# Four buffers for the high parts of the soft experts' first weights

## The edit

The high parts get four buffers: two in `split_w` as before, and two in a new tensor `soft_high`, 3072 numbers on each partition. GpSimd's wait for `up` of the expert two before is gone, so it splits an expert's weights once they have landed and the split before is issued. The number of operations and their sizes stay.

```diff
+SOFT_HIGH = 3072
...
         inb = sb("inb", 128, 6)
+        soft_high = sb("soft_high", 128, SOFT_HIGH)
+        soft_high_at = nc.sbuf_base - 4 * SOFT_HIGH
         wrouter = sb("wrouter", 128, 2, 17)
...
-        w1_hi = [parts(f"soft_w1_high{i}", split_at, 2 * HID * i, 2 * HID, DH + 1).rearrange(halves, a=2) for i in range(2)]
+        w1_hi = [parts(f"soft_w1_high{i}", at, 2 * HID * (i % 2), 2 * HID, DH + 1).rearrange(halves, a=2)
+                 for i, at in enumerate((split_at, split_at, soft_high_at, soft_high_at))]
...
-                        pe.matmul(o, x_hi[:, k, :], w1_hi[q % 2][:, k, cols], start=k == 0, stop=False)
+                        pe.matmul(o, x_hi[:, k, :], w1_hi[q][:, k, cols], start=k == 0, stop=False)
                         pe.matmul(o, x_hi[:, k, :], w1_lo[q][:, k, cols], start=False, stop=False)
-                        m = pe.matmul(o, x_lo[:, k, :], w1_hi[q % 2][:, k, cols], start=False, stop=k == 1)
+                        m = pe.matmul(o, x_lo[:, k, :], w1_hi[q][:, k, cols], start=False, stop=k == 1)
...
                 pool.wait_ge(soft_loaded[e], 48)
-                if e >= 2:
-                    pool.wait_ge(SS["xw_mm"], e - 1)
-                pool.tensor_copy(w1_hi[e % 2], soft_w[e][0]).then_inc(SS["w_split"], 1)
+                pool.tensor_copy(w1_hi[e], soft_w[e][0]).then_inc(SS["w_split"], 1)
                 pool.wait_ge(SS["w_split"], 2 * e + 1)
-                pool.tensor_tensor(w1_lo[e], soft_w[e][0], w1_hi[e % 2], ALU.subtract).then_inc(SS["w_split"], 1)
+                pool.tensor_tensor(w1_lo[e], soft_w[e][0], w1_hi[e], ALU.subtract).then_inc(SS["w_split"], 1)
```

## The computation

```python
h = h + _L1_ffn_ref(_layernorm(h), ...)         # eight experts, top 1
h = h + _L2_attn_ref(_layernorm(h), ...)        # 12 heads of 64
h = h + _L2_ffn_ref(_layernorm(h), ...)         # soft experts
...
def _L2_ffn_ref(x, phi, w1, b1, w2, b2):
    logits = jnp.einsum('bnd,esd->bnes', x, phi)
    B, N, E, S = logits.shape                   # E = 4 experts, S = 256 slots
    dispatch = jax.nn.softmax(logits, axis=1)
    combine = jax.nn.softmax(logits.reshape(B, N, E * S), axis=-1).reshape(B, N, E, S)
    slots = jnp.einsum('bnd,bnes->besd', x, dispatch)
    h = jax.nn.gelu(jnp.einsum('besd,edh->besh', slots, w1) + b1[None, :, None, :])
    y = jnp.einsum('besh,ehd->besd', h, w2) + b2[None, :, None, :]
    return jnp.einsum('besd,bnes->bnd', y, combine)
```

## The kernel as it stood

| | |
|---|---|
| time, median of 3 runs | 248.31 us (247.91 to 250.64) |
| the profiled execution | 249.21 us, span 247.4 us on the slowest core |
| spans of the 8 cores | 243.4 to 247.4 us |
| TensorE matmul, busy | 231.7 us (94%) |
| VectorE, busy | 121.1 us (49%) |
| ScalarE, busy | 99.5 us (40%) |
| GpSimd, busy | 57.4 us (23%) |
| the four copies of line 1408 | 5.8 us, 1462 ns each |
| the four subtractions of line 1410 | 14.5 us, 3614 ns each |

### One profiled run, no edit

The page is one execution under the profiler, slowest core; times in us unless marked ns, Lnnn a source line. Parts: engine busy times, 40 slices in busy tenths (PEclk is TensorE's granted clock), DMA queues, the critical chain, the costliest instruction groups (busy, mean ns, idle before and its releaser), DMA issues.

```text
span 247.4 us, 4630 instructions; the slowest of 8 cores (243.4 to 247.4 us)
## 1 busy us (share of the span) xinstructions
PE 231.7 (94%) x1851; PEld 179.7 (73%) x1867; DVE 121.1 (49%) x339; ACT 99.5 (40%) x195; POOL 57.4 (23%) x76
## 2 busy tenths in 40 slices
PE   7998899799989999999999998889999899899994
PEld 3786657388868799999595756785967557669993
DVE  2858758612782531312416349796153343454632
ACT  3633245173086520102425357785244222572112
POOL 5998912600000400069000006270000010000000
PEclk9999999999759999999999999999999999999998
DMA  6999999995000595599896094000000000000000
GB/s 135 262 255 232 241 380 310 340 323 213 3 0 3 133 249 131 137 269 268 222 267 185 1 265 164 3 0 0 3 0 3 0 3 0 3 0 3 0 3 13
DMA packets 9766, 31.03 MB, mean 125 GB/s; under 512 B 1792, under 2 KB 3116, under 8 KB 9520
## 3 DMA queue, kind: packets, MB, share of 16 engines
q1 hardware_dynamic: 9600, 30.14, 43.5%
q10 hardware_dynamic: 144, 0.59, 0.7%
HBM read 30.64 MB, written 0.08 MB: 124 GB/s over the span
## 4 chain that ended last, share of the span: by engine, by line
PE 75%; DVE 13%; ACT 3%; DMA 3%; issue 2%; SPq 1%; DVEq 0%; ACTq 0%
PE ps L1099 9%; PE ps L1119 9%; PE ps L183 7%; PE ps L1104 6%; PE ps L759 5%; PE ps L1328 5%; PE ps L1348 4%; DMA early<-in_pl_w 3%; PE ps L784 3%; PE ps L559 2%; PE ps L1317 2%; PE ps L795 2%; DVE early L402 2%; PE ps L1318 2%; PE ps L1285 1%
## 5 line engine op out<-in xcount | busy, mean ns | idle before, releaser
L183 PE MATMUL ps<-idle 128*128 128x512 bf16 x175 | 46.8, 395 | 2.5 <-POOL idle L1638 1.3
L183 PEld LDWEIGHTS ps<-idle 128*128 128x128 bf16 x191 | 19.3, 103 | 18.4 <-issue 3.2
L178 ACT ACT_TABLE_LOAD x21 | 26.9, 1283 | 1.1 <-PEq L1854 0.7
L1132 ACT ACTIVATE early<-ps 128x408 f32<-128x408 f32 (+2 forms) x18 | 7.6, 423 | 41.7 <-PE ps L1104 41.6
L1191 DVE TENSOR_TENSOR ht<-early,ps 128x408 f32<-128x408 f32 (+2 forms) x18 | 8.5, 471 | 30.9 <-ACT early L1132 30.1
L1099 PE MATMUL ps<-xm,big_w 128*128 128x102 f32 (+1 forms) x192 | 22.5, 267 | 0.0
L1099 PEld LDWEIGHTS ps<-xm,big_w 128*128 128x128 f32 (+1 forms) x192 | 22.0, 182 | 0.1
L1119 PE MATMUL ps<-big_w,ht 128*128 128x192 f32 (+1 forms) x96 | 19.7, 343 | 0.0
L1408 POOL CAST soft_w_high<-big_w 97x1536 fp32r<-97x1536 f32 x4 | 5.8, 1462 | 59.3 <-PE ps L1306 37.7
L1119 PEld LDWEIGHTS ps<-big_w,ht 128*128 128x128 f32 (+1 forms) x96 | 15.2, 189 | 1.8 <-DVE ht L1191 0.3
L384 POOL TENSOR_SCALAR early<-ident,vec 96x96 f32<-96x96 f32 x27 | 14.3, 549 | 2.1 <-DMA ident<-in_ident 2.1
(11 more groups left out here) (252 smaller groups left out, 412.8 us busy)
## 6 DMA issues: line engine op xcount, KB each, us to landing
big_w<-in_m_up SPq DMA_DIRECT2D x8, 768.0 KB, 20.4
big_w<-in_soft_w SPq DMA_DIRECT2D x8, 576.0 KB
big_w<-in_m_down SPq DMA_DIRECT2D x8, 384.0 KB, 21.2
big_w<-in_m_up SPq DMA_DIRECT2D x8, 288.0 KB, 5.9
attn_w<-in_a_k SPq DMA_DIRECT2D x2, 576.0 KB, 12.1
big_w<-in_m_down SPq DMA_DIRECT2D x8, 144.0 KB, 7.2
attn_w<-in_m_shared_up SPq DMA_DIRECT2D x1, 1152.0 KB, 8.1
rows<-in_rows SPq DMA_DIRECT2D x1, 872.5 KB
```

The costliest lines, as they stand in the source:

```text
L178: act.activation(warm[:, c:c + 1], eps[:, :], fn)
L183: pe.matmul(ps[:, bank, :], idle[:, 0:128], idle, start=True, stop=True)
```

## Timing with the edit

Change in run time: +2.9%.

| | before | after |
|---|---|---|
| time, median of 7 runs | 249.34 us (247.91 to 250.64) | 256.42 us (255.51 to 264.73) |
| ratio of the times | | 1.029, 95% interval 1.0254 to 1.0326 |
| the profiled execution | 249.21 us, span 247.4 us | 264.73 us, span 262.9 us |
| spans of the 8 cores | 243.4 to 247.4 us | 248.9 to 254.3 us, core 7 262.9 us |
| TensorE matmul, busy | 231.7 us | 242.2 us |

The kernel became 2.9% slower. That one is the profiled execution, and its core 7 lost more than in the other runs, so the lines of after are read on core 6, the core that the rows of before come from.

A forecast was written before the change was run, and what follows sets the result against it. It took TensorE as the main engine, with the chain of waits in the norm running through VectorE. Its terms, +2.3 +2.7 -1.0 = +4.0 us, gave 252.3 us, range 249.2 to 255.3.

The forecast's parts named there:

- The splits shorten no wait and only move GpSimd's busy time.: Soft experts: no TensorE wait names GpSimd, so four buffers only shift when GpSimd is busy in SBUF, which VectorE feels.
- The soft stage gives back 1.0 us.: Dispatch weights, line 1504, before the first hidden matmuls: without GpSimd's copy beside them some 1.0 us comes back.
- The moved splits meet the norm and hold up the residual add by 2.3 us and the normalization by 2.7 us.: Norm, lines 1225 and 503: add waits until 122.2 us, +2.3; normalization meets the fourth expert's split, +0.2 to 3.7, say 2.7.
- The prediction's reading that whatever works in SBUF alone waits: VectorE in soft stage and norm: operations working in SBUF alone wait until GpSimd's instruction is over; no size of its own.
- The sum ended there.: Whole kernel: the sum held only +2.3 and +2.7 in the norm and -1.0 in the soft stage, +4.0 us.

## Afterwards

### Why the prediction was right in direction and too small

The forecast was 252.3 us, 4.0 us above the 248.31 us of the first three runs; measured was 256.42 against 249.34 us, 7.1 us slower.

- *The splits shorten no wait and only move GpSimd's busy time.* Right. With the four buffers alone and the splits where they were, the ratio was 0.998 (0.9951 to 1.001), and with the splits held back only until the norm was over the gain was the 1.0 us of the next step.
- *The soft stage gives back 1.0 us.* Right: it went from 60.9 to 59.95 us on every core, through the dispatch weights that took 2.02 us beside GpSimd's copy and 1.01 us without it.
- *The moved splits meet the norm and hold up the residual add by 2.3 us and the normalization by 2.7 us.* Right that VectorE waits, and the sum of 5.0 us agrees with the 5.07 us measured (2.46 to a median of 7.53 us on seven cores), but in part by luck: 2.7 was picked from a range of 0.2 to 3.7 us, and single cores lost 4.4 to 6.4 us. The shares were other than said. On six of eight cores the cast ahead of the add, which the sum left out, was caught first, 3.14 us for 0.26 on core 6; there the add then waited for the fourth split's copy, 1.50 us for 0.42, and the normalization took 2.42 us for 0.57. The prediction's reading that whatever works in SBUF alone waits was also too wide, as the statistics took 0.36 us beside a running subtraction. This wait is the main cause of the slowdown: with the same buffers and the splits held back until the norm was over, the kernel took 248.63 us against 249.70, ratio 0.9951.
- *The sum ended there.* This is the step that failed. It let everything behind the norm run as before, only later. But TensorE stood still for the added time (6.19 us for 0.39 on core 6), its granted clock fell to half, and the attention's projections behind it took 7.74 us for 5.57, +2.17 us that the sum lacked. Keeping TensorE busy with 28 more matmuls on zeros brought the projections back to 5.56 to 6.34 us; the ratio was 1.0205 (1.0151 to 1.0259) for 1.029 (1.0254 to 1.0326).
- *The time was summed for one core.* It is that of the slowest of eight, and the clock does not fall alike on all. With only the third split early the norm lost 1.8 to 3.3 us instead of 4.4 to 6.4, yet the kernel was as slow as with both (257.41 us): in the traced execution one core's clock stayed at half until well into the attention, which took 17.75 us there for 12.65. With 15 more matmuls on zeros that kernel took 252.26 us, ratio 1.0108. In the change as it is, the same was seen on one core of the profiled execution. The slowest of the others spans 6.9 us more than the slowest core before, which is nearly the 7.1 us measured: the slowest core loses more in the projections (2.53 us) than the median, and 0.53 us of it came before the norm.

### What to carry to other kernels

Before work on GpSimd is moved earlier, look at what VectorE does in SBUF in the stretch where it will land: large GpSimd operations belong beside stretches in which VectorE reads PSUM or waits, as here under the attention's projections, not beside a norm whose small operations are all on the path. With the splits held back until the projections, norm and projections took 2.46 and 5.57 us as before. When a delay falls on the path, also count what TensorE does meanwhile: matmuls that bridge a norm of known length are no bridge once it is longer, and the lower clock behind the gap is a second charge that on some core can exceed the first. With one split early, the slowest core of the traced execution lost 3.07 us in the norm and 9.25 us in the projections and the attention behind it. With eight cores, sum for the worst of them.

### What the runs showed of the hardware that was not expected

- The clock's answer to a standstill is not the same on all cores. With the whole change and 31 matmuls on zeros to bridge the norm for 11, one core whose TensorE had stood still for 1.43 us had projections of 5.57 us, another with 1.43 us had 7.20 us; with the third split alone early, a gap of 2.17 us left one core at full clock and 2.24 us took another's away.
- The fall can come after the standstill. With the third split alone early, the slowest core's TensorE was at work again at 123.37 us; the clock was 1.00 from 122 to 124 us, 0.58 from 124 to 126 with TensorE busy 2.00 of 2.00 us, and 0.50 after that.
- It may also not come back soon. On that core it stayed at 0.50 from 134 to 144 us while the records show TensorE busy for 10.00 of 10.00 us; why it stayed there, the runs do not show. The Trainium skill, page "TensorE: Matmul & The Clock Gate", section "What's actually happening", has two states of the clock, 1.2 and 2.4 GHz; the stretches agree, with 0.50 and 1.00 except where a change falls into one (0.79).
- A small VectorE operation can slip into the gap between two GpSimd instructions. With the change, on core 7, GpSimd's copy was over at 120.58 us and its subtraction began at 120.66; the cast began at 120.59 and took 0.26 us as before, and the add behind it took 3.46 us. On the two cores on which the cast came through there (5 and 7) the norm lost 6.4 and 6.2 us, on the six others 4.4 to 5.8 us.
